# A transformer decoder layer: split bf16 score stacks staged in DRAM replaced by fp32 scores on groups of 32 rows

**Trace summary.** The page is one execution under the profiler, slowest core; times in us unless marked ns, Lnnn a source line. Parts: engine busy times, 40 slices in busy tenths (PEclk is TensorE's granted clock), DMA queues, the critical chain, the costliest instruction groups (busy, mean ns, idle before and its releaser), DMA issues.

```text
span 193.9 us, 5094 instructions; the slowest of 8 cores (184.8 to 193.9 us)
## 1 busy us (share of the span) xinstructions
PE 143.9 (74%) x1804; PEld 100.6 (52%) x1804; DVE 84.8 (44%) x210; ACT 60.1 (31%) x117; POOL 23.6 (12%) x40
## 2 busy tenths in 40 slices
PE   0068990282978319558799589989999999999891
PEld 0156770151557218347575335354776766858690
DVE  1768792225771015456523353841444310263442
ACT  0045140040038402004583101252551544542320
POOL 6865020010000000000400052000000000020200
PEclk9999998567599856966999978995555555599998
DMA  3713668759123727501004571344000000000021
GB/s 103 164 30 73 158 97 71 117 90 119 38 88 71 81 55 112 69 5 42 23 5 162 131 136 34 133 146 127 0 5 7 0 3 3 0 3 0 0 57 54
DMA packets 12251, 12.67 MB, mean 65 GB/s; under 512 B 2088, under 2 KB 10996, under 8 KB 11844
## 3 DMA queue, kind: packets, MB, share of 16 engines
q1 hardware_dynamic: 12228, 12.35, 32.5%
HBM read 7.36 MB, written 4.68 MB: 62 GB/s over the span
## 4 chain that ended last, share of the span: by engine, by line
PE 45%; DMA 29%; DVE 10%; issue 6%; SPq 3%; ACT 2%; POOL 2%; POOLq 1%; DVEq 0%; ACTq 0%
DMA qk_stack<-qk_scr 20%; PE csums L543 7%; PE score_exp L529 7%; PE csums L308 6%; PE proj L314 4%; PE score_max L512 4%; DVE xn L1528 3%; PE sums L308 3%; DMA qk_scr<-q_parts 3%; PE score_max L391 2%; DMA w_raw<-L_attn_Wq 2%; PE proj L345 2%; DMA cq_scr<-cq_parts 2%; DMA cq_stack<-cq_scr 2%; SPq L945 2%
## 5 line engine op out<-in xcount | busy, mean ns | idle before, releaser
L308 PE MATMUL csums<-ones 128*128 128x512 bf16 x76 | 24.9, 433 | 0.0
L1267 ACT ACTIVATE cprobs<-score_exp 77x512 f32<-77x512 f32 x32 | 18.2, 591 | 19.7 <-PE score_exp L529 19.3
L1619 DVE TENSOR_REDUCE cneg_max<-score_max 128x4 f32<-128x308 f32 x32 | 14.7, 477 | 19.6 <-PE score_max L512 19.2
L391 PE MATMUL score_max<-qk_stack 112*64 112x128 bf16 x128 | 8.7, 286 | 19.5 <-DMA qk_stack<-qk_scr 19.5
L1267 ACT ACTIVATE probs<-score_exp 128x512 f32<-128x512 f32 x24 | 13.5, 597 | 16.6 <-PE score_exp L429 13.5
L1084 POOL TENSOR_SCALAR spread<-moments 128x4 f32<-128x4 f32 x6 | 2.2, 367 | 131.5 <-DVE moments L1520 131.5
L391 PEld LDWEIGHTS score_max<-qk_stack 112*64 112x64 bf16 x128 | 5.8, 146 | 23.6 <-issue 23.4
L1619 DVE TENSOR_REDUCE neg_max<-score_max 128x4 f32<-128x512 f32 (+1 forms) x24 | 15.8, 687 | 3.9 <-PE score_max L391 3.6
L529 PE MATMUL score_exp<-cq_stack,ck_stack 53*77 53x128 bf16 x128 | 16.1, 286 | 0.8 <-ACT cprobs L1267 0.5
L1608 DVE COPY k_low<-qk_stack 48x2048 bf16<-48x2048 bf16 x4 | 2.8, 692 | 28.0 <-DMA qk_stack<-qk_scr 28.0
L529 PEld LDWEIGHTS score_exp<-cq_stack,ck_stack 53*77 53x77 bf16 x128 | 11.2, 156 | 7.3 <-issue 7.0
(11 more groups left out here) (141 smaller groups left out, 235.9 us busy)
## 6 DMA issues: line engine op xcount, KB each, us to landing
qk_stack<-qk_scr SPq DMA_DIRECT2D x4, 384.0 KB
cq_stack<-cq_scr SPq DMA_DIRECT2D x8, 192.0 KB
qk_stack<-qk_scr SPq DMA_DIRECT2D x4, 256.0 KB
ck_stack<-ck_scr SPq DMA_DIRECT2D x8, 122.7 KB
qk_scr<-k_parts SPq DMA_DIRECT2D x2, 384.0 KB, 6.5
qk_scr<-q_parts SPq DMA_DIRECT2D x2, 384.0 KB, 4.0
cq_scr<-cq_parts SPq DMA_DIRECT2D x2, 384.0 KB, 3.1
x<-x SPq DMA_DIRECT2D x2, 256.0 KB, 4.3
```

The source lines that it names most:

```text
L308: nc.tensor.matmul(dst[:, :, :].rearrange("p b t -> p (b t)"), ones[:, 0:P], ones[:, 0:BANK], start=True, stop=True)
L391: last = nc.tensor.matmul(dst[HALF * j:HALF * j + HALF, T * i:T * i + T], qk_stack[0:ROW1, u, 0, j, i, b, HALF:T], qk_stack[0:ROW1, u, 1, ...
L1267: nc.scalar.activation(dst, src, ACT.Exp).then_inc(exp_done, 1)
L1619: nc.vector.tensor_reduce(dst, src, AX_X, ALU.max, negate=True).then_inc(max_taken, 1)
```

**Starting point.**

| what | before |
|---|---|
| time, median of 3 runs | 196.11 us (195.37 to 196.42) |
| span of the profiled execution, slowest core | 193.9 us (cores 184.8 to 193.9 us) |
| PE busy | 143.9 us (74%) |
| PEld busy | 100.6 us (52%) |
| DVE busy | 84.8 us (44%) |
| ACT busy | 60.1 us (31%) |
| POOL busy | 23.6 us (12%) |
| mean granted TensorE clock, slowest core | 0.803 of 2.4 GHz |
| chain of waits, by engine | PE 45%, DMA 29%, DVE 10%, issue 6% |

**Computes.**

```python
# x [64,128,128] fp32, ctx [64,77,128] fp32, mask [64,77]; 16 heads of 8 elements
x = x + self_attention(layernorm(x))        # causal window of 64 keys, softmax over the window
x = x + cross_attention(layernorm(x), ctx)  # scores + mask * -100, biases on q, k, v and o
x = x + ffn(layernorm(x))
# attention, for each head: scores = (x Wq)(y Wk)^T * 8**-0.5; probs = softmax(scores); (probs (y Wv)) Wo
# ffn: xr, xk mix each token with the one before it by mu_r, mu_k
#      sigmoid(xr Wr) * (relu(xk Wk)**2 Wv)
```

**Change tried.** The three-way split and the scratch tensors in DRAM go. Queries and keys stay in SBUF as fp32, all 16 heads on 128 partitions: a group of 32 partitions holds four heads. GpSimd makes four copies of queries and keys, each with three of the four heads of every group set to zero, so that one fp32 matmul with 32 contraction rows yields the scores of four heads side by side, 512 columns for self-attention (308 for the row maximum of cross-attention). The window mask is added in PSUM by four bf16 matmuls of 128 columns a tile, the cross mask by one of 308 columns, or in the exponential's bias; the negated maximum is added by a bf16 matmul of 512 columns. `scores` takes two to four tiles and issues their steps in turn, most often on two different groups of rows. The work is cut into eight units of two batch rows (four self, four cross), each with 8 tiles for the maximum and 8 for the exponential; the order of the units mixes self and cross. The eight PSUM banks are handed out by hand in the order of the program, and the matmuls on ones are gone.

```diff
-
-
-
-
...
-    ck_scr = scratch("ck_scr", [NQ, ROWS_BIAS, U, J, I, NC])
+    x_pairs = x.rearrange("(n b) t d -> n t b d", b=PAIR)
+    out_pairs = out.rearrange("(n b) t d -> n t b d", b=PAIR)
...
+            def take(key, n):
+                for s, value in taken[n]:
+                    pe.wait_ge(s, value)
+                taken[n] = ()
+                bank_of[key] = banks[n]
+                return banks[n]
...
-            def max_upper(q, u, b):
-                pe.wait_ge(self_in[u], 48 * q + 48)
-                if q == 0:
-                    pe.wait_ge(fixed_rows[u], 2)
-                dst = max_bank((q, u, b))
-                for i in range(I):
-                    for j in range(J):
-                        last = nc.tensor.matmul(dst[HALF * j:HALF * j + HALF, T * i:T * i + T],
-                                                qk_stack[0:ROW1, u, 0, j, i, b, HALF:T],
-                                                qk_stack[0:ROW1, u, 1, j, i, b, :],
-                                                start=True, stop=True)
-                last.then_inc(max_made, 1)
...
+            def add_window(dst, which, r, c):
+                g = slice(32 * r, 32 * r + 32)
+                nc.tensor.matmul(dst[:, :].rearrange("p (i k) -> p i k", i=I)[:, :, 32 * c:32 * c + 32],
+                                 window_rows[which][g, c, :],
+                                 ident_rows[g, :].unsqueeze(1).to_broadcast([32, I, 32]),
+                                 start=(c == 0), stop=False, skip_group_check=True, tile_position=(32 * r, 0))
+
+
+            def max_step(s, p, b, r, n, step):
+                key = (s, p, b, r)
+                g = slice(32 * r, 32 * r + 32)
+                if step == 0:
+                    dst = take(("max",) + key, n)
+                    if s == SELF:
+                        pe.wait_ge(windows_ready, 2)
+                        pe.wait_ge(ident_rows_made, 1)
+                    else:
+                        pe.wait_ge(mask_rows_in, 64)
+                        pe.wait_ge(ones_made, 1)
+                        c = TC * (PAIR * p + b)
+                        nc.tensor.matmul(dst[:, 0:I * TC], ones[32 * r:32 * r + 3, :],
+                                         mask_rows[32 * r:32 * r + 3, c:c + TC].unsqueeze(1).to_broadcast([3, I, TC]),
+                                         start=True, stop=False, skip_group_check=True, tile_position=(32 * r, 0))
+                dst = bank_of[("max",) + key]
+                if s == SELF and step < 4:
+                    add_window(dst, 1, r, step)
+                if step == 4:
+                    if s == SELF:
+                        pe.wait_ge(kq_split, p + 1)
+                        q, k = kq[p][g, 1, T * b:T * b + T], kq_heads[p][g, :, 0, T * b:T * b + T]
+                    else:
+                        pe.wait_ge(cq_ready, p + 1)
+                        pe.wait_ge(ck_split, p + 1)
+                        q, k = kq[p][g, 1, T * b:T * b + T], ck_heads[p][g, :, TC * b:TC * b + TC]
+                    nc.tensor.matmul(dst[:, 0:I * KEYS[s]], q, k, start=False, stop=True, skip_group_check=True,
+                                     tile_position=(32 * r, 0)).then_inc(max_made, 1)
+                    max_no[key] = len(max_no) + 1
+                    taken[n] = ((max_taken, max_no[key]),)
+
...
+                        k = kq[p][g, 0, T * b:T * b + T]
+                    else:
+                        pe.wait_ge(ck_ready, p + 1)
+                        pe.wait_ge(cq_split, p + 1)
+                        k = ck[p][g, TC * b:TC * b + TC]
+                    nc.tensor.matmul(dst[0:KEYS[s], :], k, kq_heads[p][g, :, 1, T * b:T * b + T],
+                                     start=(s == CROSS), stop=False, skip_group_check=True,
+                                     tile_position=(32 * r, 0))
+                if step == 5:
+                    u = unit_no[s, p]
+                    pe.wait_ge(shift_ready, u + 1)
+                    pe.wait_ge(pair_sel_made, 1)
+                    nc.tensor.matmul(dst[0:KEYS[s], :], pair_sel[g, b, 0:KEYS[s]],
+                                     shift[g, u].rearrange("p i t -> p (i t)"), start=False, stop=True,
+                                     skip_group_check=True, tile_position=(32 * r, 0)).then_inc(exp_made, 1)
+                    exp_no[key] = len(exp_no) + 1
+                    taken[n] = ((exp_done, exp_no[key]),)
+
+
+            def scores(*tiles):
+                for step in range(6):
+                    for what, s, p, b, r, n in tiles:
+                        if what == "M":
+                            max_step(s, p, b, r, n, step)
+                        else:
+                            exp_step(s, p, b, r, n, step)
+
+            def turn_max(s, p, n):
+                u = unit_no[s, p]
+                pe.wait_ge(max_split, u + 1)
+                pe.wait_ge(ident_b_made, 1)
+                pe.wait_ge(max_parts_zero, 1)
+                nc.tensor.matmul(take(("maxT", s, p), n)[:, 0:T], max_parts[:, u].rearrange("p r c n -> p (r c n)"),
+                                 ident_b[:, :], start=True, stop=True).then_inc(maxT_made, 1)
+                taken[n] = ((shift_ready, u + 1),)
+
+
+            def attend(s, p, b, half, n):
+                u = unit_no[s, p]
+                key = ("sums", s, p)
+                dst = bank_of[key] if key in bank_of else take(key, n)
+                pe.wait_ge(v_ready if s == SELF else cv_ready, p + 1)
+                pe.wait_ge(exp_done, max(exp_no[s, p, b, 2 * half + rr] for rr in range(2)))
...
-                        c = HALF * (2 * i + j)
...
-                                                probs[:, b, c:c + HALF], start=(j == 0), stop=(j == 1),
...
-                pv_no[q, u, b] = len(pv_no) + 1
+                    for c in range(4):
+                        r, i = 2 * half + c // 2, 2 * (c % 2) + j
+                        last = nc.tensor.matmul(dst[32 * c:32 * c + 32, T * (2 * b + half):T * (2 * b + half) + T],
+                                                v_heads[s][p % 2][0:KEYS[s], b, I * r + i, :],
+                                                probs[u % 2][0:KEYS[s], b, r, T * i:T * i + T],
+                                                start=(j == 0), stop=(j == 1), tile_position=(0, 32 * c))
+                pv_no[s, p, b, half] = len(pv_no) + 1
                 last.then_inc(pv_done, 1)
...
+            def split_kq(p):
+                pool.wait_ge(kq_ready, p + 1)
+                pool.wait_ge(head_mask_made, 1)
+                for i in range(I):
+                    last = nc.gpsimd.tensor_scalar(kq_heads[p][:, i].rearrange("p t n -> p (t n)"),
+                                                   kq[p][:, :, :].rearrange("p t n -> p (t n)"),
+                                                   head_mask[:, i:i + 1], 1.0, ALU.mult, ALU.mult)
+                last.then_inc(kq_split, 1)
...
+            def split_max(s, p):
+                u = unit_no[s, p]
+                dve.wait_ge(max_taken, max(max_no[s, p, b, r] for b in range(PAIR) for r in range(R)))
+                dve.wait_ge(max_parts_zero, 1)
+                whole = neg_max[:, u].rearrange("p r b i -> p r (b i)")
+                nc.vector.tensor_copy(max_parts[:, u, :, 0, :], whole).then_inc(max_high, 1)
+                dve.wait_ge(max_high, u + 1)
+                nc.vector.tensor_tensor(max_parts[:, u, :, 1, :], whole, max_parts[:, u, :, 0, :], ALU.subtract)\
+                    .then_inc(max_split, 1)
+
+
+            def take_maxT(s, p):
+                u = unit_no[s, p]
+                dve.wait_ge(maxT_made, u + 1)
+                dve.wait_ge(max_mask_made, 1)
+                nc.vector.tensor_tensor(shift[:, u], bank_of["maxT", s, p][:, 0:T].unsqueeze(1).to_broadcast([P, I, T]),
+                                        max_mask[:, :].unsqueeze(2).to_broadcast([P, I, T]), ALU.mult)\
...
+        UNITS = [(SELF, 0), (SELF, 1), (CROSS, 0), (SELF, 2), (CROSS, 1), (SELF, 3), (CROSS, 2), (CROSS, 3)]
...
+            scores(("M", 0, 0, 1, 0, 5), ("M", 0, 0, 0, 2, 6), ("M", 0, 0, 1, 1, 0), ("M", 0, 0, 0, 3, 7))
```

More of the change, by code:

```diff
@@ L76, in decoder_layer @@
         ident = sb("ident", [P, P])
[L77 to L80, removed]
+        neg_half = sb("neg_half", [P, PAIR])
+        ident_b = sb("ident_b", [P, P], BF16)
+        ident_rows = sb("ident_rows", [P, 32], BF16)
+        ident_sum = sb("ident_sum", [P, 32])
+        ident_groups = sb("ident_groups", [P, 4, R, 32], BF16)
+        ones = sb("ones", [P, P], BF16)
+        head_mask = sb("head_mask", [P, I])
+        max_mask = sb("max_mask", [P, I])
+        pair_mask = sb("pair_mask", [P, PAIR])
+        pair_sel = sb("pair_sel", [P, PAIR, P], BF16)
+        window = [sb(f"window{n}", [P, P], BF16) for n in range(2)]
+        window_rows = [sb(f"window_rows{n}", [P, 4, P], BF16) for n in range(2)]
+        w_raw = sb("w_raw", [P, 8, P])
         wT = sb("wT", [P, 13, P])
```

(293 more changed lines are left out.)

2143 lines of the change are left out of this document (730 added, 1413 removed).

**Outcome.** Slower: a run takes 4.2% more time than it did.

The kernel after the change takes 203.59 us (median of 6, 203.01 to 203.81) against 195.97 us (193.78 to 197.20), a ratio of 1.042 with a 95% interval of 1.032 to 1.053: slower, by 7.6 us between the medians. 160 us were forecast. The kernel before, run again beside the experiments, had medians of 195.5 and 194.4 us; the kernel after was timed only once in this way, so a difference between it and an experiment is good to some 1.5 us.

A forecast was written before the change was run, and what follows sets the result against it. Bound taken: TensorE waiting for stacks through DRAM in self-attention, later TensorE full at half clock. Scores 80, sums 22, projections and transposes 52 make 154 us; 6 us of start and tail give 160 us, range 138 to 190.

The forecast's parts named there:

- 6 us of idle TensorE: Whole kernel: start and tail add 6 us beyond TensorE's 154 us, gaps short because self and cross units fill each other's waits.
- 80 us for scores with masks and shifts: Scores of self- and cross-attention: fp32 matmuls 77 us on two overlapping row groups, 80 us with masks and shifts.
- DMA waits leave the chain, 38 us and more: Self-attention: the three longest DMA waits, 17.6 + 10.4 + 10.2 = 38 us, are removed, and some smaller ones.
- Row groups overlap; if not, 233 us: Score matmuls: two row groups run at once, 77 us; without overlap scores cost 153 us, kernel about 233 us; slower 0.10.
- The fp32 part, forecast at 77 us: fp32 score matmuls: 153 us one after another, 77 us with two row groups running at the same time.
- The price of 1.33 us a pair: Scores: one fp32 matmul of 512 columns takes 1.33 us, by proportion from 0.8 us for 308 columns.
- Masks and shifts fit beside the neighbour's fp32 matmuls, 80 us in all: Scores: masks and shifts run to a good part beside the neighbouring tile's fp32 matmuls, so 77 us becomes only 80 us.
- Sums 22 us, projections and transposes 52 us: TensorE's other work: 64 sets of attention sums 15 to 29 us, say 22; projections and transposes 52 us.
- The clock comes on top, as stretches full of 53-row work ran at half clock and those with 114-row work at full clock: TensorE clock: two groups of 32 rows are nearer to 53-row work; half clock throughout the scores costs some 25 us more.

**Why the prediction was wrong.**

**The main cause of the loss is the fp32 score matmuls.** They, with masks and shifts, hold TensorE for 96.5 us; the bf16 stacks held it for 45.5 us. Against these 51 us more, and 7.6 us more of other work, stand only 18.1 us of idle time saved and 32.5 us of matmuls on ones, which leaves the profiled span 8.0 us longer. Leaving out the matmuls on ones gains nothing by itself: the kernel before without them was not faster (199.8 against 195.5 us). With queries and keys in bf16, all else as in the changed kernel, the time was 184.7 us, although TensorE was at half clock for longer: fp32 costs 18.9 us and turns a gain of 4.4% into a loss of 4.2%. The clock has a part beside it: it decides whether a core ends level with the kernel before or 9 us later, as the last point below shows. The Trainium skill, "FP8 and Floating Point Precision", section "TensorE Precision Notes", says that true fp32 makes four passes through the array. The traces agree, with somewhat more than four times: at half clock a pair of 512-column tiles took 1.92 us in fp32 and 0.42 us in bf16.

**The step of the prediction that failed is its sum of what the kernel needs: 6 us of idle TensorE, which came to 31.9 us, and 80 us for scores with masks and shifts, which came to 96.5 us.** These two make up the 42 us by which the profiled span, 201.9 us, exceeds the 160 us forecast; the errors of the other terms cancel to within 1 us.

The three measured steps from one kernel to the other, by medians of all executions: the matmuls on ones out of the kernel before, 195.5 to 199.8 us (+4.3); the stacks in DRAM replaced by masked copies, small units and mixed order, with bf16 scores, to 184.7 us (-15.1); fp32 instead of bf16, to 203.6 us (+18.9).

Point by point:

- *DMA waits leave the chain, 38 us and more.* Right that they leave: DMA went from 29% to 3% of the chain. But a wait off the chain is a gain only if the engine that waited has less to do than the time allows. All the new structure with bf16 scores was worth 15.1 us beside the kernel before without its matmuls on ones, not 38.
- *Row groups overlap; if not, 233 us.* Right: two 512-column fp32 matmuls took 1.01 us at full clock. The fp32 part, forecast at 77 us, measured 79.4 us, but that it is so near is luck. The price of 1.33 us a pair was scaled up from a 308-column matmul, timed for the most part at full clock, where a pair in fact took 1.01 us. At half clock it took 1.92 us, and 52.9 of the 79.4 us were spent there. A price too high and a clock left out cancelled. The Trainium skill, "TensorE: Matmul & The Clock Gate", section "The mechanism", tells that tiles on different row groups run together, and the trace agrees.
- *Masks and shifts fit beside the neighbour's fp32 matmuls, 80 us in all.* Wrong: 96.5 us. In the chain they stand in line, 0.43 us of shift and 0.52 us of mask a pair at half clock. Leaving out the window masks alone saved 5.7 us by the medians and 3.4 us between cores with the same half-clock time.
- *Sums 22 us, projections and transposes 52 us.* Near: 24.3 us and 49.2 us. The sums were priced as if at half clock, though 80 of the 256 records used for it ran at full clock.
- *6 us of start and tail beyond TensorE's work, short gaps.* This is the largest miss: TensorE was idle for 31.9 us. 9.7 us of it lie in two gaps before 11 us, which the sum had set beside TensorE's work. Another 5.5 us lie between 140.7 and 149.5 us, in three gaps where the chain stands with VectorE's residual add and layer norm and no score tile fills the wait. Three gaps from 185.3 to 190.1 us make 3.3 us, and the end behind TensorE's last matmul another 3.3 us; the rest is short waits. No experiment acted on these gaps. The forecast 154 + 6 = 160 us became 170 + 32 = 202 us.
- *The clock comes on top, as stretches full of 53-row work ran at half clock and those with 114-row work at full clock.* Seen but never put in the sum, and priced for the scores only. The two stretches were also misread: of the 5 us from 150 to 155 us only 1.4 us were 53-row matmuls, and most were 128-row transposes and projections, while from 127 to 130 us 53-row matmuls ran at a granted clock of 1.00. Half-clock time rose from 76 to 99 us on the slowest core. Within the changed kernel, cores at half clock for 72 to 79 us finished in 191.6 to 194.3 us (192.7 on average) and those at 99 us in 201.0 to 202.3 us. Cores of the kernel before with the same 72 to 79 us needed 192.7 us on average in one set of executions and 191.9 us in another. So at the same half-clock time the two kernels are about level: the work ate the gain, and the longer half-clock stretch on one or more cores of each execution made the 7.6 us of loss.

Putting 60 matmuls on ones back into the changed kernel raised the mean clock to 0.84 to 0.90 in the profiled execution, but the four runs lay between 191.3 and 205.0 us. The fastest of them is under the kernel before, so a clock held on all cores might undo the loss, but not give the 36 us forecast; it was not shown how to hold it. Why one core gets full clock back at 114 us and another only at 138 us, in the same code, stays open.

**What to carry to other kernels.**

Before counting a DMA wait as a gain, add up what the engine that waited will do instead, and subtract filler work on both sides: here 51 us of new score work met 18 us of idle time saved, with 32.5 us of filler gone. A sum of an engine's work is a lower bound; gaps at the start, at a stage boundary and in the tail, with the short waits between, came to 32 us and have to be read from the dependencies. Before trading a split into bf16 parts for fp32, price the fp32 tiles at either clock (here 1.01 and 1.92 us a pair) and see whether TensorE has room for the dearer one.

**What the runs showed of the hardware.**

- Half clock with TensorE full: on the slowest core TensorE was busy for all of 116 to 130 us at a granted clock of 0.50, at 1.2 GHz, after the clock had fallen near 66 us behind a stretch 69% idle. From 95 to 138 us it was busy but for 0.1 us, all at half clock. With matmuls on ones put in at other places, the clock of one core fell to half at 84.4 us right after 4 us at full clock without a gap. The same kinds of tile ran at full clock from 170 to 180 us. In these stretches being busy neither raised the clock nor kept it.
- Equal code, unequal cores: over six executions 47 of 48 cores fell into two groups, near 192.7 and near 201.7 us, by how long they stayed at half clock (72 to 79 us, or 99 us).
- Four row groups at once gain over two, at full clock. The chain of the kernel after has four maximum tiles of 512 columns (x8) in 1.25 us and two (x4) in 0.91 to 0.97 us, 0.31 against 0.47 us a tile:

```profile
18.81 1.25 PE bank L277 x8
...
21.42 0.91 PE bank L277 x4
...
23.12 0.97 PE bank L277 x4
```
